# Re-ordering a key projection over four engines, and moving one subtraction from VectorE to GpSimd

### What is the reference?

```python
def _fq_sym(x, axis):
    s = jnp.max(jnp.abs(x), axis=axis, keepdims=True) / 127.0
    s = jnp.maximum(s, 1e-08)
    q = jnp.clip(jnp.round(x / s), -127.0, 127.0) * s
    return x + jax.lax.stop_gradient(q - x)
...
q = (x @ Wq + bq).reshape(1, B * N, H, hd)
kv = (cond @ Wkv + bkv).reshape(1, -1, 2, H, hd)
k, v = (kv[:, :, 0], kv[:, :, 1])
...
k = _fq_sym(k, axis=-1)
v = _fq_sym(v, axis=2)
attn = jnp.einsum('bhqd,bhkd->bhqk', q, k)
```

### What was edited?

In `first_keys` every VectorE step signals a semaphore of its own in place of `link`, and the steps of neighbouring groups are interleaved, so that an instruction waits for one that was issued two or more places earlier. The subtraction of the high part (`rest`) moves from VectorE to GpSimd, behind its reciprocals. The parts get four buffers (`RP`) in place of two, TensorE transposes a group four groups after projecting it, and ScalarE copies values and transposed parts ahead of its casts. TensorE waits for four memsets in place of ten at the start. In `first_values` GpSimd no longer clears `vq`; ScalarE writes zeros to the half of it that is padding, and issues 17 of the 34 correction stores. In `first_attention` GpSimd clears the padding of the keys before the shift rows of `p`, and TensorE waits for the first four memsets only.

```diff
-            RC = 6
+            RC, RP = 6, 4
...
-            parts = self.sb(ctx, "k_parts", [P, 2, 4, GT, D], BF16)
+            parts = self.sb(ctx, "k_parts", [P, RP, 4, GT, D], BF16)
...
-                pe.wait_ge(zeroed, 10)
+                pe.wait_ge(zeroed, 4)
...
-                    if g >= 2:
-                        turn(g - 2)
-                turn(NG - 2)
-                turn(NG - 1)
+                    if g >= 4:
+                        turn(g - 4)
+                for g in range(NG - 4, NG):
+                    turn(g)
...
+                def rest(i):
+                    g.wait_ge(high_done, i + 1)
+                    if i >= 2:
+                        g.wait_ge(parts_ready, i - 1)
+                    for s, n in spans(i):
+                        chained(g.tensor_tensor(tmp2[0:n, i % 2, s, :], kf[0:n, i % 2, s, :], parts[0:n, i % RP, HI, s, :], ALU.subtract))
+                    g.sem_inc(to_middle, 1)
...
                     g.sem_inc(ip_ready, 1)
+                    if i >= 1:
+                        rest(i - 1)
+                rest(NG - 1)
...
-                v.wait_ge(zeroed, 10)
                 v.wait_ge(ld_w, 32)
...
+                v.wait_ge(zeroed, 10)
+
+                def over(g, op, signal):
+                    todo = spans(g)
+                    for s, n in todo[:-1]:
+                        self.link(v, op(s, n), self.dv)
+                    op(*todo[-1]).then_inc(signal, 1)
...
-                for g in range(NG):
-                    scales(g)
-                    if g >= 1:
-                        rest(g - 1)
-                    whole(g)
-                    if g >= 1:
-                        last(g - 1)
-                    scaled(g)
-                    largest(g)
-                rest(NG - 1)
-                last(NG - 1)
...
+                for g in range(NG + 3):
+                    when(g, largest_key)
+                    when(g - 1, whole)
+                    when(g, scale)
+                    when(g - 1, larger_value)
+                    when(g, reciprocal)
+                    when(g - 1, scaled)
+                    when(g, multiplied)
+                    when(g - 3, last)
+                v.wait_ge(v_larger, NG)
...
-                for g in range(NG):
-                    if g >= 3:
-                        evacuate(g - 3)
-                    if g >= 1:
-                        high(g - 1)
-                    values(g)
-                    if g >= 1:
-                        middle(g - 1)
-                evacuate(NG - 3)
-                high(NG - 1)
-                middle(NG - 1)
-                evacuate(NG - 2)
-                evacuate(NG - 1)
...
+                for g in range(NG + 4):
+                    when(g, values)
+                    when(g - 4, evacuate)
+                    when(g - 1, high)
+                    when(g - 2, middle)
...
-                g.memset(vq[:, :, :, :], 0.0).then_inc(zeroed, 1)
                 g.memset(ones[:, :], 1.0).then_inc(zeroed, 1)
-                g.wait_ge(zeroed, 2)
+                g.wait_ge(zeroed, 1)
+
+            def store_corrections(eng, x):
+
+                for h in range(HEADS + 1):
+                    b, r = (h // HB, (h % HB) * VQ) if h < HEADS else (0, 0)
+                    eng.dma_start(self.d_v0[h, KT + x, :].rearrange("(q n) -> q n", n=P), hlT[r:r + VQ, x, b, :]).then_inc(stored, 16)
+
+            @block.scalar
+            def _(a):
+
+                a.activation(vq[:, :, :, HD:2 * HD].rearrange("p h t d -> p (h t) d"), along(self.onesf[:, 0:HD], 1, HEADS // 2 * NKT),
+                             ACT.Copy, scale=0.0).then_inc(pads, 1)
+                a.wait_ge(ready, 1)
+                store_corrections(a, 1)
...
+                g.memset(Kb[0:E_ROWS, :, sh.NK:sh.NK + PAD], 0.0).then_inc(init, 1)
+                g.wait_ge(init, 4)
                 g.memset(p[96:P, :, :], SHIFT).then_inc(init, 1)
-                g.memset(Kb[0:E_ROWS, :, sh.NK:sh.NK + PAD], 0.0).then_inc(init, 1)
                 g.wait_ge(init, 5)
...
-                pe.wait_ge(init, 5)
+                pe.wait_ge(init, 4)
```

More of the change, by code:

```diff
@@ L636, in first_keys @@
             rk_tmp = self.sb(ctx, "k_recip_tmp", [P, GT, HEADS])
-            ip = self.sb(ctx, "k_recip_parts", [P, 2, GT, HEADS, IROWS], BF16)
+            ip = self.sb(ctx, "k_recip_parts", [P, RP, GT, HEADS, IROWS], BF16)
             iT = self.sb(ctx, "k_recip_T", [HEADS * IROWS, 2, GW], BF16)
             v_abs = self.sb(ctx, "v_abs", [P, 2, GT, D])
-            parts = self.sb(ctx, "k_parts", [P, 2, 4, GT, D], BF16)
+            parts = self.sb(ctx, "k_parts", [P, RP, 4, GT, D], BF16)
             kT = self.sb(ctx, "k_T", [P, 2, 4, 2, GW], BF16)
@@ L645, in first_keys @@
             kv_ready, kv_seen, v_taken = self.sem(ctx, "kv_ready"), self.sem(ctx, "kv_seen"), self.sem(ctx, "v0_taken")
-            to_cast, cast = self.sem(ctx, "k_to_cast"), self.sem(ctx, "k_cast")
+            k_largest, k_scale, k_whole, v_larger = (self.sem(ctx, n) for n in ("k_largest", "k_scale", "k_whole", "v_larger"))
+            to_high, high_done, to_middle, middle_done = (self.sem(ctx, n) for n in ("k_to_high", "k_high", "k_to_middle", "k_middle"))
             parts_ready, parts_T = self.sem(ctx, "parts_ready"), self.sem(ctx, "parts_transposed")
@@ L718, in turn @@
                                 pe.transpose(self.PS[:, 4 + i // 2, :].bitcast(BF16)[:, at:at + KT],
-                                             parts[0:KT, g % 2, i, j, c * P:(c + 1) * P], self.idb[0:KT, 0:KT])
+                                             parts[0:KT, g % RP, i, j, c * P:(c + 1) * P], self.idb[0:KT, 0:KT])
                     for j, n in tiles(g):
                         last = pe.transpose(self.PS[0:HEADS * IROWS, 6, :].bitcast(BF16)[:, j * KT:(j + 1) * KT],
-                                            ip[0:KT, g % 2, j, :, :].rearrange("p h r -> p (h r)"), self.idb[0:KT, 0:KT])
+                                            ip[0:KT, g % RP, j, :, :].rearrange("p h r -> p (h r)"), self.idb[0:KT, 0:KT])
                     last.then_inc(parts_T, 1)
@@ L768, in _ @@
                     g.wait_ge(rk_ready, i + 1)
-                    if i >= 2:
-                        g.wait_ge(parts_T, i - 1)
+                    if i >= RP:
+                        g.wait_ge(parts_T, i - RP + 1)
                     for s, n in spans(i):
-                        r, t, d = rk[0:n, b, s, :], rk_tmp[0:n, s, :], ip[0:n, b, s, :, :]
+                        r, t, d = rk[0:n, b, s, :], rk_tmp[0:n, s, :], ip[0:n, i % RP, s, :, :]
                         chained(g.tensor_copy(d[:, :, :, 3], r))
@@ L795, in _, with keys_of @@
                 v.sem_inc(bias_ready, 1)
-                def scales(g):
-                    b = g % 2
-                    v.wait_ge(kv_ready, g + 1)
+                v.wait_ge(zeroed, 10)
[4 more added lines that the diff above has]
+                    op(*todo[-1]).then_inc(signal, 1)
+                def keys_of(g, s, n):
+                    return self.PS[0:n, 2 * (g % 2), :].rearrange("p (t d) -> p t d", d=D)[:, s, :]
@@ new lines, in scale_of, with largest_key, scale @@
+                def scale_of(g, s, n):
+                    return sk[0:n, :, g * GT + s.start:g * GT + s.stop].rearrange("p h t -> p t h")
+                def largest_key(g):
+                    v.wait_ge(kv_ready, g + 1)
+                    over(g, lambda s, n: v.tensor_reduce(scale_of(g, s, n), by_head(keys_of(g, s, n)), AX.X, ALU.max,
+                                                         apply_absolute_value=True), k_largest)
+                def scale(g):
+                    v.wait_ge(k_largest, g + 1)
+                    over(g, lambda s, n: v.tensor_scalar(scale_of(g, s, n), scale_of(g, s, n), 1.0 / 127.0, 1e-8, ALU.mult, ALU.max), k_scale)
@@ L800, in scales, with reciprocal @@
+                def reciprocal(g):
+                    v.wait_ge(k_scale, g + 1)
                     if g >= 2:
                         v.wait_ge(ip_ready, g - 1)
[L802 to L822, removed]
-                    v.wait_ge(v_taken, g + 1)
-                    for s, n in spans(g):
-                        top = self.v_top[0:n, s, :]
-                        self.link(v, v.tensor_tensor(top, v_abs[0:n, g % 2, s, :], top, ALU.max), self.dv)
@@ L859, in _, with multiplied @@
-                rest(NG - 1)
-                last(NG - 1)
+                    over(g, lambda s, n: v.reciprocal(rk[0:n, g % 2, s, :], scale_of(g, s, n)), rk_ready)
+                def multiplied(g):
+                    v.wait_ge(rk_ready, g + 1)
+                    if g >= 2:
+                        v.wait_ge(k_whole, g - 1)
+                    over(g, lambda s, n: v.tensor_tensor(by_head(tmp[0:n, g % 2, s, :]), by_head(keys_of(g, s, n)),
+                                                         along(rk[0:n, g % 2, s, :], 3, HD), ALU.mult), kv_seen)
@@ new lines, in whole, with scaled @@
+                def whole(g):
```

(48 more changed lines are left out.)

### What does the profiler show before the change?

The page is one execution under the profiler, slowest core; times in us unless marked ns, Lnnn a source line. Parts: engine busy times, 40 slices in busy tenths (PEclk is TensorE's granted clock), DMA queues, the critical chain, the costliest instruction groups (busy, mean ns, idle before and its releaser), DMA issues. The chain is left out here.

```text
span 6314.5 us, 180489 instructions
## 1 busy us (share of the span) xinstructions
PE 5663.1 (90%) x64257; PEld 2223.0 (35%) x64264; DVE 5327.8 (84%) x8826; ACT 4621.8 (73%) x4630; POOL 3820.7 (61%) x4116
## 2 busy tenths in 40 slices
PE   8787399999999999999999999999999694699974
PEld 5565123333323332332332332333233443354442
DVE  4187799999989998999999998999899535577778
ACT  4466039999989998998998998999899321366644
POOL 5433138888888887888888888888888200100000
PEclk9899569999999999999999999999999797799987
DMA  6655400100101101001011010110110101877750
GB/s 230 258 133 123 133 15 10 26 15 17 26 8 25 20 11 27 15 17 24 7 28 19 12 26 11 22 22 8 28 17 13 38 1 34 125 116 114 114 93 21
DMA packets 178691, 315.60 MB, mean 50 GB/s; under 512 B 91555, under 2 KB 137636, under 8 KB 173170
## 3 DMA queue, kind: packets, MB, share of 16 engines
q1 hardware_dynamic: 177768, 303.45, 22.9%
HBM read 198.26 MB, written 113.07 MB: 49 GB/s over the span
## 5 line engine op out<-in xcount | busy, mean ns | idle before, releaser
L1426 DVE TENSOR_REDUCE a_mx<-PS 128x1 f32<-128x512 f32 x6620 | 3984.5, 679 | 220.2 <-PE PS L1310 216.5
L1397 ACT ACTIVATE a_e<-PS,a_sk 126x1024 f32<-126x1024 f32 x3264 | 3630.6, 1113 | 386.2 <-PE PS L1293 133.0
L1164 POOL TENSOR_SCALAR a_p<-a_e 126x1024 f16<-126x1024 f32 x3264 | 3410.4, 1045 | 570.3 <-ACT a_e L1397 345.3
L1310 PE MATMUL PS<-a_K,a_Q 48*128 48x512 bf16 (+1 forms) x6884 | 2106.8, 383 | 33.1 <-POOL a_K L1129 32.4
L1293 PE MATMUL PS<-a_Q,a_K 54*128 54x512 bf16 x6528 | 1979.0, 383 | 33.5 <-issue 24.2
L1337 PE MATMUL PS<-a_e,a_sel 126*32 126x256 f32 x26112 | 1990.6, 381 | 0.0
L1333 PE MATMUL PS<-a_p,a_V 128*32 128x256 f16 x13056 | 959.0, 284 | 44.6 <-issue 32.2
L1293 PEld LDWEIGHTS PS<-a_Q,a_K 54*128 54x128 bf16 x6528 | 369.3, 94 | 1384.1 <-issue 1321.5
L1333 PEld LDWEIGHTS PS<-a_p,a_V 128*32 128x32 f16 x13056 | 337.3, 93 | 1376.2 <-issue 1291.5
L1337 PEld LDWEIGHTS PS<-a_e,a_sel 126*32 126x32 f32 x26112 | 755.4, 110 | 7.9 <-issue 1.4
L2326 DVE TENSOR_REDUCE b_mx<-PS 128x1 f32<-128x512 f32 x803 | 504.3, 683 | 188.3 <-PE PS L2210 188.1
(11 more groups left out here) (339 smaller groups left out, 3454.7 us busy)
## 6 DMA issues: line engine op xcount, KB each, us to landing
b_K<-d_k SPq DMA_DIRECT2D x210, 200.1 KB, 6.1
a_K<-d_k SPq DMA_DIRECT2D x99, 400.2 KB
b_V<-d_v SPq DMA_DIRECT2D x36, 832.0 KB, 12.2
d_k<-k_T SPq DMA_DIRECT2D x100, 252.0 KB, 4.4
d_k<-k1p SPq DMA_DIRECT2D x16, 1200.8 KB, 6.1
d_v<-v1v SPq DMA_DIRECT2D x24, 768.0 KB, 7.8
a_V<-d_v SPq DMA_DIRECT2D x68, 204.0 KB, 2.9
d_v<-vq SPq DMA_DIRECT2D x17, 803.2 KB
```

The costliest lines, as they stand in the source:

```text
L1164: g.tensor_scalar(p[0:rows, kk % RE, :], e[0:rows, kk % RE, :], 1.0, SHIFT, ALU.mult, ALU.add).then_inc(rounded, 1)
L1310: last = pe.matmul(self.PS[:, M_BANK + j % sh.SLOTS, c0:c0 + wd], Qb[M_ROWS, ii % 4, t * P:(t + 1) * P], Kb[M_ROWS, (ii // NC) % 2, k0:k0 ...
L1397: a.activation(e[0:r, kk % RE, :], self.PS[0:r, e_bank(i, s):e_bank(i, s) + 2, :], ACT.Exp, scale=skb[0:r, hb, s:s + 1]).then_inc(exp_done, 1)
L1426: v.tensor_reduce(mx[:, col:col + 1], bank, AX.X, ALU.max).then_inc(max_done, 1)
```

### What were the times without the change?

| what | before |
| --- | --- |
| median of 3 runs | 6314.11 us |
| profiled execution | 6316.26 us, span 6314.5 us |
| busy, share of the span | PE 90%, DVE 84%, ACT 73%, POOL 61% |
| stretch 200 to 540 us (second keys' end, first keys) | PE 271.28, DVE 214.40, ACT 202.61, POOL 134.33 us busy of 340 |
| stretch 600 to 700 us (first keys' end, first values) | PE 21.94, DVE 76.34, ACT 14.92, POOL 28.54 us busy of 100 |
| first score of the first attention on PE | at 744.26 us |

### What happened to the run time?

New time over old: 0.9856, so faster.

The changed kernel takes 6224.12 us (median of 4 runs, 6220.10 to 6229.71) beside 6314.82 us for the kernel before (6314.06 to 6318.07). The ratio is 0.9856 with a 95% interval of 0.9839 to 0.9873, so it is 1.4% or 90.7 us faster; the prediction was 6235 us. The profiled execution spans 6225.8 us in place of 6314.5.

What follows compares the result with a forecast made beforehand. VectorE was taken to bound first keys at 6.25 us a group, with TensorE next at about 5.1. The terms 48 - 2 + 20 + 8.5 + 5 = 79.5 us gave 6235 us, range 6212 to 6262.

Steps and rivals of the forecast that it cites:

- three stages in a row: First keys, first values and attention's start follow one another, so what each gives back moves the end; sum 79.5 us.
- the subtraction taken from it, its wait and the gaps between linked instructions: First keys: VectorE loses the 0.69 us subtraction, a 0.25 us wait on a cast, and most gaps between linked instructions.
- TensorE next at about 5.1 us: First keys: with VectorE freed, TensorE becomes the next bound, at 6.27 - 1.16, about 5.1 us a group.
- The term of the loop: First keys: 5.3 us a group in place of 6.25, GpSimd partly holding up VectorE; 50 x 0.95 = 48 us gained.
- The cost of start and drain: First keys: a larger memset at the start and a longer drain cost some 2 us.
- The 19 us of the clear: First values: without GpSimd's 21.86 us clear of vq, two VectorE instructions no longer take 19.33 us; 19 us gained.
- Halving the 34 correction stores over two queues: First values: the stores take 17.66 us on one queue, half of that on two; 8.5 us gained.
- 28.5: First values as a stage: 19 us from the clear, 1 us from unlinked rounding, 8.5 us from the stores.
- 1 us for the rounding: First values: rounding without links gains 1 us.
- The start of attention: TensorE no longer waits for the 6.92 us memset, but then for its first loads; 5 us gained.
- The danger named: First keys: GpSimd and VectorE shut each other out, 7 us a group, 37 us lost, about 6318 us; slower 0.02.

### Why was the prediction right, and where its sizes were off?

**Direction and range were right.** The prediction was 6235 us with a range of 6212 to 6262, by a sum of 79.5 us from three stages in a row; the kernel took 6224.12 us in place of 6314.82. The traces give 59.2 us in first keys, 24.2 in first values and 5.9 at the start of attention. That the forecast came within 11 us is in part luck, since the errors of its sum have both signs: the loop of first keys gave 18.6 us more than the sum has for it, the start and end of that stage cost 5.4 us more, and first values gave 4.3 us less.

**The main cause is the new order in first keys, in which VectorE's steps are interleaved.** Before, nearly every VectorE step waited for its own semaphore, and a group took 6.27 us while TensorE idled 1.16 us of it. Interleaved so that no instruction waits for the one right in front, with the subtraction still on VectorE, nine instructions fit into 4.3 us, TensorE works without a pause and a group takes 4.95 us. That kernel took 6219.89 us, no more than the full change; first keys lasted 293.3 us in place of 351.8. The new order comes with four buffers, later transposes and another order on ScalarE, which no run took away by themselves. That VectorE's order is the part that counts is read from the trace before: of the 6.27 us of a group VectorE waited 0.25 us for another engine, and the rest was its own instructions and links. Changes on the other engines alone could thus have given the loop some 13 us at most (an estimate, 51 x 0.25), of the 58 that the stage gained in this kernel.

**What the prediction credited to the wrong part.** It said that VectorE bounds the loop, which was so, and that the subtraction taken from it, its wait and the gaps between linked instructions would free it, with TensorE next at about 5.1 us. The subtraction was not needed for that: moved to GpSimd alone, with the old order kept, it brought first keys to 308.7 us (5.38 us a group, VectorE still the bound, 6238.63 us in all); on top of the new order it brought 0.7 us. The gains of the two parts do not add up because the new order by itself already reaches TensorE's 4.96 us a group, and nothing below that shows.

**The term of the loop was mis-sized.** It took 5.3 us a group, so 48 us, because GpSimd would partly hold up VectorE. The hold-up came: the subtraction takes 1.29 us (median) and stretches one VectorE instruction of 0.6 to 0.7 us to 1.4 to 1.7 in a period. But VectorE had room for it: with eight instructions and the stretch it needs 4.5 to 4.7 us, still below TensorE's 4.96 (not 5.1, as the prediction had it). The loop gave 66.6 us from first to last projection. A hold-up should have been added to VectorE's own sum and compared with TensorE's, not added to the period.

**The cost of start and drain was too small.** Some 2 us were taken; 7.4 us it was. The drain grew by 5.6 us, since with transposes four groups behind, four more remain after the one that follows the last projection, where two did before, and they go one after another through one set of banks. The granted clock is 0.52 there (546 to 564 us), so that such a run takes 1.84 us in place of 1.04. TensorE's timeline of the changed kernel:

```profile
546.14 1.32 PE L719 MATMUL PS<-idb,k_parts 126*128 126x126 bf16 x16 [4.54 <-DVE k_parts L859]
...
550.07 1.84 PE L719 MATMUL PS<-idb,k_parts 126*128 126x126 bf16 x16 [2.40 <-ACTq L915]
...
554.74 1.84 PE L719 MATMUL PS<-idb,k_parts 126*128 126x126 bf16 x16 [2.63 <-ACTq L915]
...
559.19 1.84 PE L719 MATMUL PS<-idb,k_parts 126*128 126x126 bf16 x16 [2.40 <-ACTq L915]
```

They start 3.9 to 4.7 us apart, and the last three wait 2.4 to 2.6 us for ScalarE's copies. The start lost 1.8 us, because the larger parts take a longer memset on GpSimd (6.93 us in place of 3.51), which now holds a VectorE cast that no longer waits for it; the memsets behind it hold a second cast, 1.60 us in place of 0.43. The timelines of GpSimd and VectorE:

```profile
278.71 6.93 POOL L753 MEMSET k_parts<- 128x8192 bf16 x1
...
282.20 3.72 DVE L798 CAST bkv_parts<-bkv 128x512 bf16<-128x512 f32 x1 [63.86 <-DMA bkv<-in_L_xattn_bkv_dram]
```

**First values: the clear was right, the stores were not.** The 19 us of the clear came as forecast: with GpSimd's clear put back alone the two scalings took 19.33 us again and the stage 97.3 us in place of 78.2. Halving the 34 correction stores over two queues was to give 8.5 us; put back on one queue alone the stage was 4.5 us longer. The sum took the 17.66 us of one queue as time to issue 34 stores at an even pace. But in the kernel before too the first three took 3.3 us and eight later ones 3.5 us, and on either number of queues the first corrections come slowly, while the value stores are still moving (351 GB/s between 632 and 636 us in the changed kernel); that the one makes the other is argued, not shown. The stage as a whole gave 24.2 us, not 28.5. In the traces it is 18.7 us up to the first rounding, where 19 were forecast; 2.5 us from there to the first correction, where the sum has 1 us for the rounding, which also lost its links and semaphore increments; and 3.0 us from the first correction to the end, where it has 8.5. Eight roundings take 7.4 us in place of 9.3 to 9.7, but the second eight then wait 6.42 us for stores in place of 4.76.

**The start of attention** gave 5.9 us where 5 were forecast, and as forecast the first score now waits for its load. The danger named, GpSimd and VectorE shutting each other out so that a group takes 7 us, did not come: they hold each other up for about 1 us of a period, and VectorE has that to spare.

### What carries over to other kernels?

When an engine works through a chain of its own semaphores, re-order independent steps so that none waits for the one right in front, before moving work away from it: here that order, with the buffers that came with it, was worth 58 us without the move, and the move to GpSimd, on top, under 1. Sum each engine's work per period first; what is freed below the next engine's floor (here TensorE's 4.96 us) gives nothing. And count a deeper pipeline's drain: two groups more went with a drain 5.6 us longer here.

### What did the runs show of the hardware?

Where the next VectorE instruction does not wait for it, an instruction lets that one start before its own recorded end. The subtraction of 126x512 was recorded with 0.68 us and the next instruction began 0.60 us after it in the interleaved order; linked, with a semaphore increment behind it, the same subtraction took 0.69 us and the next began 0.84 us after it. The Trainium skill ("VectorE: DVE Perf Modes", section "The DRAIN you can't avoid") says of a chain of copies that leaving out the semaphores saved nothing, and also that an instruction which is not held starts earlier. These traces agree with the second: a maximum of the same size was followed after 0.60 us interleaved, and after 0.72 us linked without an increment. So the semaphore did cost something here, 0.12 us, and the increment as much again; for this mix the measurement decides.

GpSimd holds some VectorE instructions for the whole of its own, and others not at all. Beside its 21.86 us clear, two scalings of a tile in SBUF took 19.33 us together, which took 0.61 without it, while a maximum of two halves of a tile took 0.43 us and a memset 1.45, the same as without it. Beside its subtraction, which reads two tiles, a VectorE maximum of two tiles that began 0.05 us later ended 0.55 us behind the subtraction's end. In the kernel with the old order and the move the subtraction fell beside a reduction from PSUM and a small scaling, and only the scaling was longer, 0.41 us in place of 0.20. So what GpSimd's work costs depends on which instruction of VectorE it meets. The Trainium skill ("SBUF — State Buffer", section "Who interferes with whom") states this as an exclusive lock on a shared pair of ports: VectorE instructions with two inputs in SBUF contend with GpSimd instructions that read SBUF and not with those that only write, and VectorE instructions in a two-port mode, which scalings can enter, contend with both. The traces agree with that rule by these numbers; that the scalings ran in such a mode no row shows.

So the move made VectorE's load larger, not smaller: in 200 us of the loop it was busy 185.49 us with the subtraction on GpSimd and 174.21 us with it on VectorE, at the same period.
